# Weights of a three-stage block on eight cores: staged loads and casts, or loads that convert, issued by GpSimd

### What is the reference?

```python
def _L0_ffn_ref(x, q_w, k_w, v_w, o_w, sel_v_w, sel_o_w, route_scale):
    gate_v = _get_sel_gate(x, sel_v_w, rs)      # sigmoid, top 2 of 8 experts, per head
    gate_o = _get_sel_gate(x, sel_o_w, rs)
    q = jnp.einsum('bsd,hpd->bhsp', x, q_w.reshape(H, P, D))
    k = jnp.einsum('bsd,hpd->bhsp', x, k_w.reshape(H, P, D))
    xv = jnp.einsum('bsd,hedp->bshep', x, v_w.reshape(H, E, D, P))
    v = jnp.einsum('bshep,bshe->bhsp', xv, gate_v)
    att = jax.nn.softmax(jnp.einsum('bhqp,bhkp->bhqk', q, k) * SCALE, axis=-1)
    ctx = jnp.einsum('bhqk,bhkp->bqhp', att, v)
    weighted = ctx[:, :, :, None, :] * gate_o[..., None]
    return jnp.einsum('bshep,hepd->bsd', weighted, o_w.reshape(H, E, P, D))
...
    x = x + 0.5 * _L0_ffn_ref(_layernorm(x, axis=-1), ...)
    x = x + _L0_attn_ref(_layernorm(x, axis=-1), ...)     # gated linear attention, 8 heads
    x = x + 0.5 * _L0_ffn_ref(_layernorm(x, axis=-1), ...)
```

### What does the change do?

The staging buffer STG, its two semaphores and the count `cast` go. `cast_piece` no longer casts: GpSimd itself issues the load, from float32 in HBM to bf16 in place. Each load counts on one of four semaphores in turn (`landed`), and GpSimd waits before it issues piece p until piece p - 4 has landed, so four are on the way at most. SP issues nothing but its six tiles of x. TensorE waits for weights with `weights_landed`, on all four semaphores. The order of the pieces, their places between GpSimd's other work and the waits of `wait_free` stay.

```diff
-        STG = sb("STG", 128, 1024, F32)
...
-                sp.wait_ge(S.cast, p - 1)
-                S.stg[p % 2].on(sp.e.dma_start(STG[:, (p % 2) * 512:(p % 2 + 1) * 512], P.all[p][0]))
...
             def cast_piece(p):
-                gp.wait_ge(S.stg[p % 2], p // 2 + 1)
-                S.cast.on(gp.e.tensor_copy(P.all[p][1], STG[:, (p % 2) * 512:(p % 2 + 1) * 512]))
+                if p >= 4:
+                    gp.wait_ge(S.landed[p % 4], p // 4)
+                S.landed[p % 4].on(gp.e.dma_start(P.all[p][1], P.all[p][0]))
...
+            def weights_landed(last):
+
+                for k in range(4):
+                    pe.wait_ge(S.landed[k], (last - k + 3) // 4)
...
             def head_group(f, wi, h, g):
                 b = BANK["qk"[wi], h, g]
-                pe.wait_ge(S.cast, P.last(("qk", f, h)))
+                weights_landed(P.last(("qk", f, h)))
```

More of the change, by code:

```diff
@@ L58 @@
 COMPUTE_SIGNALS = (
-    "cast",
     "ln_var", "ln_veps", "ln_lg", "ln_rstd", "ln_half", "ln_nmr", "ln_xst", "ln_tp", "ln_xn",
@@ L71 @@
 )
-DMA_SIGNALS = ("ident_in", "const_in", "stg0", "stg1", "gsc0", "gsc1", "gbc", "y_out")
+DMA_SIGNALS = ("ident_in", "const_in", "landed0", "landed1", "landed2", "landed3", "gsc0", "gsc1", "gbc", "y_out")
 class Pieces:
@@ L280, in build_program @@
         S.x_in = [Signal(stk.enter_context(nc.semaphore(f"x_in{i}")), 16) for i in range(NT)]
-        (S.cast, S.ln_var, S.ln_veps, S.ln_lg, S.ln_rstd, S.ln_half, S.ln_nmr, S.ln_xst, S.ln_tp,
+        (S.ln_var, S.ln_veps, S.ln_lg, S.ln_rstd, S.ln_half, S.ln_nmr, S.ln_xst, S.ln_tp,
          S.ln_xn,
@@ L293, in build_program @@
             Signal(stk.enter_context(nc.semaphore(n)), 1) for n in COMPUTE_SIGNALS)
-        S.ident_in, S.const_in, S.stg0, S.stg1, S.gsc0, S.gsc1, S.gbc, S.y_out = (
+        S.ident_in, S.const_in, S.landed0, S.landed1, S.landed2, S.landed3, S.gsc0, S.gsc1, S.gbc, S.y_out = (
             Signal(stk.enter_context(nc.semaphore(n)), 16) for n in DMA_SIGNALS)
-        S.stg = (S.stg0, S.stg1)
+        S.landed = (S.landed0, S.landed1, S.landed2, S.landed3)
         S.gsc = (S.gsc0, S.gsc1)
@@ L633, in select_gates @@
                 b = BANK["sel", g]
-                pe.wait_ge(S.cast, P.last(("fsel", f)))
+                weights_landed(P.last(("fsel", f)))
                 pe.wait_ge(S.ln_xn, 2 * f * NT + 4 * g + 4)
@@ L659, in expert_group @@
                 w = value_weights(f, h)
-                pe.wait_ge(S.cast, P.last(("fv1", f, h)))
+                weights_landed(P.last(("fv1", f, h)))
                 pe.wait_bank(freed, b)
@@ L693, in output_group @@
                 pe.wait_ge(S.gctx, SL(f, n) * 4 + tl + 1)
-                pe.wait_ge(S.cast, P.last(("fo1", f, n // 4)))
+                weights_landed(P.last(("fo1", f, n // 4)))
                 pe.wait_bank(freed, b)
@@ L782, in key_group @@
                 hp, q4 = u // 4, u % 4
-                pe.wait_ge(S.cast, P.last(("gw", hp * 3)))
+                weights_landed(P.last(("gw", hp * 3)))
                 pe.wait_ge(S.ln_xn, NT + 4 * q4 + 4)
@@ L794, in query_group @@
                 hp, q4 = u // 4, u % 4
-                pe.wait_ge(S.cast, P.last(("gw", hp * 3 + 1)))
+                weights_landed(P.last(("gw", hp * 3 + 1)))
                 pe.wait_bank(freed, z)
@@ L805, in value_group @@
                 hp, q4 = u // 4, u % 4
-                pe.wait_ge(S.cast, P.last(("gw", hp * 3 + 2)))
+                weights_landed(P.last(("gw", hp * 3 + 2)))
                 pe.wait_bank(freed, 2 + g)
@@ L819, in gate_group @@
                 h = 2 * hp + z
-                pe.wait_ge(S.cast, P.last("wg2"))
+                weights_landed(P.last("wg2"))
                 pe.wait_ge(S.g1_ev, q4 + 1)
@@ L883, in output_job @@
                 pe.wait_ge(S.og, UZ(12 + i // 4, 1) + 1)
-                pe.wait_ge(S.cast, P.last("wo1"))
+                weights_landed(P.last("wo1"))
                 pe.wait_bank(freed, n % 4)
@@ L898, in low_rank_group @@
             def low_rank_group(g):
-                pe.wait_ge(S.cast, P.last("wg1"))
+                weights_landed(P.last("wg1"))
                 pe.wait_ge(S.ln_xn, NT + 4 * g + 4)
```

### Where does the old version spend its time?

One profiled execution on the slowest core, in us unless ns is written; L12 is line 12 of the kernel. 1 busy time (PEld: TensorE's weight loads), 2 busy tenths in 40 slices (PEclk: granted clock), 3 DMA queues, 4 the chain that ended last, 5 costly groups with the idle time before them and its releaser, 6 DMA issues.

```text
span 2993.6 us, 49654 instructions; the slowest of 8 cores (2988.6 to 2993.6 us)
## 1 busy us (share of the span) xinstructions
PE 2858.5 (95%) x14184; PEld 1356.0 (45%) x14460; DVE 1751.9 (59%) x3889; ACT 918.3 (31%) x1489; POOL 1441.2 (48%) x1506
## 2 busy tenths in 40 slices
PE   6899999999999999998999889999999999999998
PEld 4344444444444444445665434444444444444443
DVE  5765656565555556456776686555555565555533
ACT  4122222222222222344663412222222222222232
POOL 1565656565656564420211065656556565656420
PEclk8999999999999999999999999999999999999999
DMA  6342323232323230440212033222223232312123
GB/s 199 87 112 85 92 82 99 82 95 82 93 70 96 81 95 29 124 130 1 66 49 76 14 101 112 88 71 90 91 82 96 85 96 82 96 64 89 36 85 141
DMA packets 147816, 257.69 MB, mean 86 GB/s; under 512 B 12768, under 2 KB 66656, under 8 KB 139360
## 3 DMA queue, kind: packets, MB, share of 16 engines
q1 hardware_dynamic: 133088, 173.06, 19.2%
q10 hardware_dynamic: 14464, 81.44, 8.3%
HBM read 245.54 MB, written 8.91 MB: 85 GB/s over the span
## 4 chain that ended last, share of the span: by engine, by line
PE 80%; DVE 10%; issue 6%; DMA 2%; ACT 1%; DVEq 0%; POOL 0%; another core or an unknown queue 0%; SPq 0%; ACTq 0%; POOLq 0%
PE psp L614 67%; PE pbb L614 7%; PE psb L614 6%; DVE ARN L1276 3%; DVE VACC L1261 2%; DMA STG<-fv 1%; DVE CTXN L1270 1%; DMA STG<-fq_t 1%; DVE ARN L1418 1%; ACT QH L1103 1%; DMA STG<-fsel_t 0%; DVE U L1320 0%; DVE VACC L1258 0%; PE pbb L627 0%; ACT L1059 0%
## 5 line engine op out<-in xcount | busy, mean ns | idle before, releaser
L1285 DVE SCALAR_TENSOR_TENSOR X<-psp,X 128x512 f32<-128x512 f32 x512 | 352.2, 688 | 579.7 <-PE psp L614 552.7
L1039 ACT ACTIVATE CTXH<-psb 128x512 bf16<-128x512 f32 x512 | 305.5, 597 | 1006.5 <-PE psb L614 978.7
L1039 ACT ACTIVATE EXPT<-psb 128x512 bf16<-128x512 f32 x512 | 305.3, 597 | 778.6 <-PE psb L614 744.0
L614 PE MATMUL psp<-WB,ARN 128*128 128x512 bf16 x1753 | 416.8, 381 | 16.2 <-DVE VACC L1261 6.8
L614 PE MATMUL psp<-WA,XN 128*128 128x512 bf16 (+1 forms) x2017 | 414.9, 353 | 13.7 <-DVE VACC L1261 10.1
L1261 DVE SCALAR_TENSOR_TENSOR VACC<-psp,GTM,VACC 128x128 f32<-128x128 f32 x1536 | 419.3, 341 | 2.6 <-DVE VACC L1261 1.8
L550 POOL TENSOR_TENSOR SCR<-SCR,CTXH 128x512 f32<-128x512 f32 x224 | 273.7, 1222 | 253.9 <-ACT CTXH L1039 253.8
L1258 DVE TENSOR_SCALAR VACC<-psp,GTM 128x128 f32<-128x128 f32 x512 | 173.2, 347 | 348.8 <-PE psp L614 314.0
L614 PE MATMUL psp<-ARN 128*128 128x512 bf16 x1505 | 361.1, 380 | 13.8 <-DVE VACC L1261 7.4
L550 POOL TENSOR_TENSOR SC<-SC,CTXH 128x512 f32<-128x512 f32 x224 | 267.2, 1193 | 188.4 <-ACT CTXH L1039 186.6
L614 PE MATMUL psp<-ARN,XN 128*128 128x512 bf16 x1253 | 297.2, 381 | 13.7 <-DVE VACC L1261 8.7
(11 more groups left out here) (149 smaller groups left out, 3205.0 us busy)
## 6 DMA issues: line engine op xcount, KB each, us to landing
STG<-fv SPq DMA_DIRECT2D x256, 256.0 KB, 2.7
STG<-fo SPq DMA_DIRECT2D x256, 256.0 KB, 2.7
ARN<-gsc ACTq DMA_DIRECT2D x64, 1024.0 KB, 6.1
STG<-fq_t SPq DMA_DIRECT2D x32, 256.0 KB, 3.3
STG<-fk_t SPq DMA_DIRECT2D x32, 256.0 KB, 2.8
y<-X ACTq DMA_DIRECT2D x16, 512.0 KB, 6.8
X<-x ACTq DMA_DIRECT2D x10, 512.0 KB, 20.6
STG<-wk_t SPq DMA_DIRECT2D x16, 256.0 KB, 2.9
```

The costliest lines, as they stand in the source:

```text
L614: return pe.e.matmul(out, lhsT, rhs, start=start, stop=stop, skip_group_check=True)
L1039: S.es.on(act.e.activation(ES(r), BS[r % 2], AF.Exp, scale=SCALE_FFN))
L1285: S.o_ev.on(v.scalar_tensor_tensor(x, PSB[BANK["o", n, j]], 0.5, x, ALU.mult, ALU.add))
```

### How fast was the old version?

| | us |
|---|---|
| Runs (3): median, lowest, highest | 2996.7, 2996.0, 2996.8 |
| Profiled execution, whole | 2995.2 |
| its span on the slowest core (core 6) | 2993.6 |
| spans of the eight cores | 2988.6 to 2993.6 |
| granted TensorE clock, mean of a core | 0.990 to 0.992 of full |

### What did the forecast say?

TensorE, busy 95% of the 2993.6 us span, was taken as the bound. Span 2993.6 - 3.6 + 5.0 - 4 = 2991.0, plus 3.2 from span to runs' median, gave 2994 us; range 2980 to 3020.

### Faster or slower?

The edit hardly moved the run time (-0.15%).

The changed kernel takes 2993.5 us in the median of 39 runs, beside 2997.2 us of the kernel before in as many runs on the same chips. The ratio is 0.9985 with a 95% interval of 0.9978 to 0.9991, so it is 4.5 us (3 to 7 us) faster. In 18 of its runs and 8 of the others one die ran slower; without these the medians are 2992.4 and 2996.7 us, and the ratio and the times given for the experiments leave such runs out. In the profiled execution the span is 2990.4 us, after 2993.6.

What follows compares the result with a forecast made beforehand.

Steps and rivals of the forecast that it cites:

- within 0.2%: Whole kernel: a change of at most 0.2% (6 us), not to be told from none; chance 0.43.
- Both weight waits go: Start: TensorE's waits for the QKW and ARN weights vanish with four loads in flight, -3.6 us.
- The third queue delays the start: Start: GpSimd's queue shares saturated DMA engines, so ScalarE's norm chain and the whole start come later, +5.0 us (0 to +11).
- GpSimd's issue: Slots: each cast becomes a load issue of 0.6 to 1.0 us on GpSimd; nobody waits at 1.0 us, 0 us.
- The bound from GpSimd's room: Slots 0 and 1: above 1.6 us an issue, GpSimd paces them and TensorE starves.
- GpSimd becomes the bound: Rival, slots 0 and 1: issues over 1.6 us delay additions; 3032 us at 2.0 us each, 3092 at 2.7; chance 0.2.
- The loads' latency: Attention part's value weights: loads issued four deep finish no later, 0 us; at worst 2.7 us at each of three places.
- VectorE against GpSimd: Context gating, line 1276: fewer collisions with GpSimd's casts cut TensorE's waits for VACC and ARN, -4 us.
- The full 14: Upper limit of the gain from fewer VectorE collisions, -14 us, if an issue does not block line 1276.
- start loses more: Rival, start: a GpSimd queue visit takes as long as an x packet, +11 in place of +5, 3000 us; chance 0.17.
- faster: Rival: the start keeps its 3.6 us and the collisions lose their full 14, 2979 us; chance 0.16.
- Loads land late: Rival, start: converting loads land much later than 2.7 us, ARN wait stays or grows by up to 7, 3001 us; chance 0.07.

Runs made afterwards that it cites:

- run 11: Changed kernel, with GpSimd issuing its first q and k piece only once the last x tile of ScalarE's queue has landed: 2993.4 us in one run.
- run 12: Changed kernel with GpSimd's wait for the value gates, and the five constants' loads moved from ScalarE's queue to SP's behind x: ratio 0.9950.
- run 9: Changed kernel with a 128x128 scratch cast behind each of GpSimd's 626 load issues from slot 0 on: runs of 2993.8 and 2996.1 us.
- run 10: Changed kernel without the feed-forward weight loads of slots 2 to 31 in both parts (376 issues fewer, results meaningless): ratio 0.9972.
- run 1: Changed kernel, with GpSimd in slot 0 of each feed-forward part waiting after its routing gates until VectorE's value gates are done: ratio 0.9947.
- run 4: Changed kernel with two loads in flight in place of four throughout: ratio 0.9968, runs of 2987.1 to 2989.4 us.
- run 2: Changed kernel, with GpSimd in slot 0 issuing six loads during the value gates, then waiting for the gates before its additions: ratio 0.9950.

### Why was the prediction right, and where it was not?

The time, 2994 us, was right to 2 us (2992.4), and so was "within 0.2%". That it came out so near is luck: the start was put 4.6 us too long and the gain from the casts 5.3 us too small, and 9.0 us of loss in slots 0 and 1 stood in no term.

- **Both weight waits go, -3.6 us.** Right: neither wait is left. The start as a whole became 3.2 us shorter, so 0.4 us is left of the next term.
- **The third queue delays the start, +5.0 us.** Wrong twice. ScalarE came 1.5 us later on core 6 and 2.3 in the mean of the cores, not 5, and the third queue was 1.8 us of the 2.3 (run 11). And "the whole start moves with it, since its first tile waits for nothing else by then" was the step that failed: with ScalarE 6 us earlier the first expert group moved by 0.6 us, since it is VectorE's work, or x ahead of it, that paces the start (run 12). The first activation came at 26.5, after 25.0 before (forecast 29; the 23.7 that it was set beside is the table load ahead of it), the key group at 42.29 after 42.43, the first expert group at 69.5, below the 72 to 76 that I gave.
- **GpSimd's issue, 0.6 to 1.0 us, 0 us of cost.** The size was near (0.57, 0.79). The bound from GpSimd's room, 1.6 us, was wrong in kind and place: 0.88 us a piece takes back the 6 us of gain in the long stretches, and 1.20 us costs some 50 us, in and behind the heads' first slots and not in slots 0 and 1. The rival "GpSimd becomes the bound" stood nearer than its chance told.
- **The loads' latency, 0 us.** Nearly right: TensorE waits 1.4 us once for wk_t and 0.4 us for wv_t.
- **VectorE against GpSimd, -4 us.** Mis-sized. Three stretches became 2.6 + 3.4 + 3.3 = 9.3 us shorter. Line 1276 took 262.2 us and takes 246.3, and its median fell from 1090 to 692 ns; in the long stretches TensorE's waits for VACC and ARN fell from 26.1 to 18.8 us. The small cast of run 9 takes the 6.0 us of the long stretches back. The 3.3 us of the attention part, where TensorE's wait for GFMH went from 5.4 to 2.2 us, it does not take back (513.5 us), so they are not shown to be the casts'. The full 14 did not come, though by run 10 an issue did not block line 1276, as the rule of the SBUF — State Buffer page of the Trainium skill (Who interferes with whom) has it.
- **What no step had: slots 0 and 1, +9.0 us.** I had GpSimd's waits for VectorE in the gates as idle time of GpSimd, and named the 7.0 us as given by VectorE's order. I did not ask what GpSimd's pauses were good for. With GpSimd held back during the gates they take 10.0 us less (run 1), and two loads in flight, which bring pauses back, make them 7.8 us shorter (run 4).

In sum: start -3.2, the long stretches and the attention part -9.3, slots 0 and 1 +9.0, rest +0.4, against -3.6 + 5.0 - 4. The rival "start loses more" fell with the shares above (by the rule of the Trainium skill's page DMA: Bandwidth & Descriptors, Queues, rings and completion order, an engine takes whole packets of descriptors in turn; the equal counts of 433, 434 and 431 agree, but the +11 us that I had worked out beside it, with 32 rows to a visit where the page has some 9 to 17 descriptors, did not come); "faster" saw 3.2 and 9.3 us of its 3.6 and 14, and was undone by the gates: run 1, without them, came to 2982 us beside its 2979. "Loads land late" fell with 3.1 us.

The best kernel seen is the changed one with the one-line wait, 0.53% faster than before; two in flight from slot 0 on and the constants on SP's queue add nothing that these runs can tell.

### What carries over to other kernels?

A wait on a side engine can be the opening through which another engine gets its work done. When a change removes pauses from GpSimd, look at VectorE's instructions on TensorE's path, those with two SBUF inputs above all (here L1226 with one went from 0.20 to 1.08 us as well), and order the two engines there by a wait: it cost one line and gave 11 us more, over twice what the change itself gave. And price a side engine's work not by its free time in a stage alone but by what it does to its neighbour at the tightest place.

### What did the runs show of the hardware?

**An issue with an addition right behind it can hold VectorE as the addition does.** Alone, an issue did not (run 2). In slot 0 of the changed kernel, GpSimd and then VectorE:

```profile
124.89 1.15 POOL L507 DMA_DIRECT2D WA<-fv  x2
126.04 1.18 POOL L547 TENSOR_TENSOR SCR<-SCR,CTXH 128x512 f32<-128x512 f32 x1
```

```profile
125.43 1.94 DVE L1265 TENSOR_TENSOR VH<-VACC 128x128 bf16<-128x128 f32 x1
```

An instruction of 0.29 us starts 0.6 us ahead of the addition, and ends 0.15 us behind it. In this trace 21 of these instructions begin during an issue. Eight take 1.46 to 1.94 us: an addition stands directly behind their issues, and begins 0.12 to 0.32 us after seven of them and 0.61 us after the one shown. The other 13 take 0.29 us, and the next addition begins at least 0.76 us after them. The distance alone does not decide: in the run with two loads in flight one that begins 0.53 us ahead of an addition behind an issue takes 0.29 us (at 159.85), and in the changed kernel nine into VH that begin with GpSimd idle, 0.01 to 0.21 us ahead of an addition, take 0.29 us as well. Under casts followed by an addition, in the kernel before:

```profile
124.70 1.30 POOL L510 CAST WA<-STG 128x512 bf16<-128x512 f32 x2
125.97 1.15 POOL L550 TENSOR_TENSOR SCR<-SCR,CTXH 128x512 f32<-128x512 f32 x1
```

```profile
125.24 0.29 DVE L1263 TENSOR_TENSOR VH<-VACC 128x128 bf16<-128x128 f32 x1
```

Issue and addition in turn were the worst row for VectorE's gates (10.8 us, against 8.2 for additions alone and 5.6 for issues alone). Whether the addition takes its hold early, or the profile shows the issue longer than it lasts, these runs do not settle.

**GpSimd's load issue** is 0.53 to 0.57 us in the mean for 128 rows of one run, and 0.77 and 0.79 us for the k and q pieces with four runs a row, so four times the runs cost it some 0.2 us more.
